# Eight cores, graph attention and a mixture of experts: fills, a moved root, W2's remainder ahead of Wo's, variances on GpSimd, another order of the last ticks

## The chip, the cores and the metric

The kernel runs on 8 cores of one Trainium2 chip. Each core holds 128 of the 1024 rows (nodes) of every batch and computes their part of the output; the cores don't talk to each other. The metric is the device time of the slowest core in microseconds (us).

## The reference

Eight batches of 1024 nodes with 128 features run through a graph attention layer and then through a dense mixture of 8 experts, each behind a layer norm and each added to its input.

```python
def gnn(x, adj, W, a):                       # x is the layer norm of the input
    h = jnp.einsum('bnd,od->bno', x, W)
    e = (h @ a_left)[:, :, None] + (h @ a_right)[:, None, :]
    e = jnp.where(e > 0, e, 0.2 * e)
    e = jnp.where(adj == 0, -1e9, e)
    return jnp.einsum('bij,bjd->bid', softmax(e), h)

def ffn(x, Wr, br, W1, b1, ..., Wo, bo):     # _bn(h) = g * (h - m) * rsqrt(v + 1e-3) + b
    w = softmax(jnp.mean(x, axis=0) @ Wr + br)
    h = relu(_bn(einsum('bfd,edh->bfeh', x, W1) + b1, ...))
    h = relu(_bn(einsum('bfeh,ehk->bfek', h, W2) + b2, ...))
    y = einsum('bfeh,ehd->bfed', h, Wo) + bo
    return einsum('bfed,fe->bfd', y, w)

x = x + gnn(layernorm(x), adj, W, a)
x = x + ffn(layernorm(x), ...)
```

The routing weights `w` come from the mean over all eight batches, so they can be had only when the attention of the last batch is done.

## The kernel before

Each engine has its own list of instructions, written out by hand; semaphores are the only tie between the lists. An engine goes through its list in order, so what stands behind a waiting instruction waits too.

**Attention.** One step of a loop per batch. VectorE takes the statistics of the features (`batch_stats`) and dot products (`node_sums`, `own_sum`), GpSimd turns them into reciprocal roots (`rstd`, a power of -0.5) and into normalised features (`scaled`, whose output is `xs`), TensorE makes the scores, VectorE (`scores`) and ScalarE the softmax, TensorE transposes the probabilities (`transpose_probs`) and multiplies them with `xs` (`attend`, line L950). `keep_warm(n)` issues n products of the unit matrix that nobody reads. Every two batches (a pair, q = 0 to 3) VectorE takes the statistics and the variances of the sum `x1` (`x1_statistics`, `x1_variance`), and GpSimd the root (`rstd2`, L402); from these follow the normalised `xn2` that the experts read. On GpSimd a root of `bn_s[:, 0:E]`, a factor of the first batch norm, stands behind batch 0's scores.

**Experts.** 16 units k: expert k mod 8 and half k div 8 of the core's 1024 tokens, 512 columns each. A unit has three layers on TensorE. Operands are split in a rounded part and a remainder (`_hi`, `_lo`, type fp32r), so that a layer takes three products: hi with hi, one remainder, the other remainder. The weights' remainders are made on GpSimd: `weights_lo` for W1, `second_weights_lo(i)` for the halves of W2, and `wo_lo` for Wo. `second_weights_lo(1)` is that of experts 0 to 3, as unit 8 and later read it.

For the units' own values, ScalarE does `relu1` (a1 from the bank), the rounding `round_a1` (`a_hi<-a`) and the cast of the gated value `round_gated` (`a_hi<-a_g`). VectorE does the remainder of a1, `remainder1` (`a_lo<-a,a_hi`, L757), the gate of layer 2's value with the routing weight (`a_g`, L734) and the remainder of the gated value, `remainder2` (`a_lo<-a_g,a_hi`, L765). The routing weights themselves are a chain of small operations on VectorE and ScalarE (`logits`, `logit_max`, `logit_off`, `route`), behind which TensorE transposes them into `route_b`.

From tick 6 on, TensorE does per tick layer 1 of unit `tick` (L1000 to L1002), layer 3 of the units whose turn it is (L1036, L1037, L1039; one unit per tick from tick 11 on, unit tick - 3), and layer 2 of unit tick - 1 (L1017 to L1025). The gate ends layer 2 and is what layer 3 reads, by way of cast and remainder. The last product of layer 3 is the one that waits for `remainder2`, the last of layer 2 for `remainder1`.

Of the kernel before, what the change touches and what calls it, by code (L numbers as in the profile page):

```python
# [32 lines left out]
def gat_moe(nc, front, x_pairs, adj, weights, out):  # L33
# [14 lines left out]
    with ctx:  # L48
# [208 lines left out]
        def await_xn2(eng, b):  # L257

            if b < B // 2:
                eng.wait_ge(xn2_ready, b + 1)  # L260
            else:
                eng.wait_ge(xn2_late_ready, b - B // 2 + 1)
# [19 lines left out]
        def cast_in(tick):  # L282

            return {7: [2, 3], 8: [4, 5, 6], 9: [7], 10: [8]}.get(tick, [tick - 2] if tick > 10 else [])
# [56 lines left out]
        def _(pool):  # L341
# [37 lines left out]
            def scaled(b):  # L379
                pool.wait_ge(n_rstd_ready, b + 1)  # L380

                if b >= XS_SLOTS:
                    pool.wait_ge(attT_psum, b - XS_SLOTS + 1)
                tt(xs[:, b % XS_SLOTS].rearrange("p (t e) d -> p t e d", e=2), pair_view(x_t[:, b % X_SLOTS]),  # L384
                   n_rstd[:, b % 3].rearrange("p (t e) -> p t e", e=2).unsqueeze(3).to_broadcast([P, TP, 2, D]),
                   ALU.mult).then_inc(xs_ready, 1)
# [10 lines left out]
                nc.gpsimd.tensor_scalar(neg_t2[:], bn_t[:, E:], -1.0, 1.0, ALU.mult, ALU.mult).then_inc(t2_step, 1)  # L397

            def rstd2(q):
                pool.wait_ge(x1_var_ready, q + 1)  # L400
                two = slice(2 * q, 2 * q + 2)
                tt(x1_rstd[:, two], x1_var[:, two], minus_half[:, 0:2], ALU.pow).then_inc(x1_rstd_ready, 1)  # L402

            def second_weights_lo(i):
                pool.wait_ge(w2_hi_ready, i + 1)
                tt(w2_lo[:, W2_PARTS[i]], w_raw[:, 1, W2_PARTS[i]], w2_hi[:, W2_PARTS[i]].bitcast(F32), ALU.subtract).then_inc(w2_lo_ready, 1)
# [15 lines left out]
            rstd(0)  # L422
            node_scores(0)
            own_score(0)
            tt(bn_s[:, 0:E], bn_t[:, 0:E], minus_half[:, 0:E], ALU.pow).then_inc(bn_step, 1)
            rstd(1)
            node_scores(1)
            own_score(1)
            scaled(0)
            for b in range(2, B + 1):  # L430
                if b < B:
                    rstd(b)
                    node_scores(b)
                    own_score(b)
                scaled(b - 1)
                if b == 3:
                    second_shifts()
                if b in (4, 6):
                    rstd2((b - 4) // 2)
# [19 lines left out]
            tt(shift_T[:], shift_T[:], bo_T, ALU.add).then_inc(shift_T_ready, 1)  # L459
            pool.wait_ge(wo_hi_ready, 1)  # L460
            await_xn2(pool, B - 1)
            tt(wo_lo[:], w_raw[:, 2], wo_hi[:].bitcast(F32), ALU.subtract).then_inc(wo_lo_ready, 1)
            pool.wait_ge(gate_ready, 4)
            second_weights_lo(1)

        @block.scalar
        def _(act):
# [143 lines left out]
            copy(route_b[:, 4:8].rearrange("p e f -> p (e f)"), bank[:, 5]).then_inc(rtb_ready, 1)  # L611
            relu2(4)
            for tick in range(6, UNITS):
                if tick > 10:
                    for k in cast_in(tick):
                        round_gated(k)
                relu1(tick)
                if tick == 6:
                    relu2(5)
                if tick in SPLIT2:  # L620
                    round_a1(tick)
                if tick <= 10:
                    for k in cast_in(tick):
                        round_gated(k)
                if tick == 8:
                    act.wait_ge(shift_psum, 1)
                    copy(shift[:], shift_ps).then_inc(shift_ready, 1)
                    act.wait_ge(routeT_psum, 1)
                    copy(routeT[:], routeT_ps).then_inc(routeT_ready, 1)
                if tick == 10:  # L630
                    act.wait_ge(yc_psum, 1)
                    copy(yc_T[:], yc_ps).then_inc(yc_ready, 1)

        @block.vector
        def _(dve):
# [50 lines left out]
            def x1_statistics(q):  # L686

                dve.wait_ge(x1_ready, 2 * q + 2)
                v.bn_stats(x1_stats[:, q].rearrange("p e n -> p (e n)"), x1[:, q].rearrange("p d e -> p (d e)")).then_inc(x1_stats_ready, 1)

            def x1_variance(q):
                dve.wait_ge(x1_stats_ready, q + 1)
                for e in range(2):
                    last = v.tensor_scalar(x1_var[:, 2 * q + e:2 * q + e + 1], x1_stats[:, q, e, 2:3], 1.0 / D, LN_EPS, ALU.mult, ALU.add)
                last.then_inc(x1_var_ready, 1)

            def x1_offset(q):

# [117 lines left out]
            for s in range(1, B):  # L816

                scores(s)
                if s + 2 < B:
                    batch_stats(s + 2, range(1))  # L820
                row_reciprocal(s - 1)
                if s in (6, 7):
                    tokens_lo(s - 6)
                if s == 6:
                    weights_hi()
                if s + 2 < B:
                    batch_stats(s + 2, range(1, TP))
                    node_sums(s + 2, range(1))
                    node_sums(s + 2, range(1, 5))
                    own_sum(s + 2)  # L830
                if s == B - 1:
                    normalise(2)
                residual(s - 1)
                if s == B - 1:
                    weights_scaled()
                if s + 2 < B:
                    node_sums(s + 2, range(5, T))
                if s in (2, 4, 6):
                    x1_statistics(s // 2 - 1)
                if s in (2, 4, 6):  # L840
                    x1_variance(s // 2 - 1)
                if s in (3, 5):
                    x1_offset((s - 3) // 2)
            row_reciprocal(B - 1)
# [1 line left out]
            last_weights_hi()  # L846
            residual(B - 1)
            x1_statistics(3)
            x1_variance(3)
            normalise(3)  # L850
            tokens_lo(3)

# [27 lines left out]
            remainder2(6)  # L880
            remainder1(9)
            remainder2(7)
            for k in range(8, LAST - 1):
                gate(k)
                if k == 8:
                    remainder1(10)
                if k >= 10:
                    remainder1(k + 1)
                remainder2(k)
            gate(LAST - 1)  # L890
            output(0, y_ready)
            last_gate()
# [4 lines left out]
        def _(pe):  # L897
# [27 lines left out]

            def keep_warm(n):
                for _ in range(n):
                    mm(bank[:, 5, 0:P], ident[:], ident[:], start=True, stop=True)  # L928

            def transpose_probs(b):  # L930
                pe.wait_ge(p_ready, b + 1)
# [153 lines left out]
            nc.tensor.transpose(bank[:, 4, 0:D], Wc[:], ident[:])  # L1085
            mm(bank[:, 4, D:2 * D], a_cols[:, 0:1].to_broadcast([P, P]), Wc[:], start=True, stop=True).then_inc(Wc_psum, 1)
            second_scales()
            keep_warm(1)

            row_scores(0)  # L1090
            keep_warm(7)
            for s in range(B):
                if s + 1 < B:
                    row_scores(s + 1)
                else:
                    layer1(0)
                if s >= 1:
                    project(s - 1)
                transpose_probs(s)
                if s in (4, 6):  # L1100
                    tokens((s - 4) // 2)
                if 2 <= s <= B // 2 + 1:
                    keep_x1(s - 2)
                if s in (3, 4, 5):
                    output_shifts(s - 3)
                if s == B - 1:
                    layer1(1)
                    tokens(2)
                    layer1(2)
                attend(s)  # L1110
# [77 lines left out]
```

## Time and profile before

| what | us |
|---|---|
| time, median of 2 runs | 97.79 (97.78 to 97.80) |
| profiled execution, its own time | 98.09 |
| its span, core 0, the slowest | 96.3 |
| spans of the other cores | 94.8 to 95.4 |
| PE (TensorE matmul) busy | 86.1 (89% of the span) |
| DVE (VectorE) busy | 77.7 (81%) |
| ACT (ScalarE) busy | 73.9 (77%) |
| POOL (GpSimd) busy | 54.5 (57%) |

The span runs from the first to the last instruction of one core in one profiled execution; what is left to the time of that execution lies around it. Busy shares are averages over the attention part and the experts, which have different limits, so the waits of each stretch have to be read, not the shares. Line numbers are those of the kernel before.

### The profile page before, as it was taken

The page shows a single profiled execution, that of the slowest core. Times are in us where ns is not written, and L with a number is a line of the kernel's source. Part 1 is how long each engine was busy: PE and PEld are TensorE (multiplying, and loading weights), DVE is VectorE, ACT ScalarE, POOL GpSimd, SP SyncE. Part 2 cuts the span into 40 slices and gives each one's busy share as a digit, 9 for nine tenths or more (in the row PEclk, how much of TensorE's full clock was granted, in tenths as well). Part 3 has the DMA queues.
Part 4 walks back from the last instruction along what each step waited for, and adds up shares of the span by engine and source line. Part 5 has one row for each costly group of instructions (what it writes and reads, how often), then busy time and mean ns, then how long its engine had stood idle before and what let it go on. Part 6 is the DMA issues. An engine that isn't in the chain of part 4 may idle for free.

```text
span 96.3 us, 1846 instructions; the slowest of 8 cores (94.8 to 96.3 us)
## 1 busy us (share of the span) xinstructions
PE 86.1 (89%) x522; PEld 71.3 (74%) x526; DVE 77.7 (81%) x289; ACT 73.9 (77%) x132; POOL 54.5 (57%) x76
## 2 busy tenths in 40 slices
PE   3993857868999999999999999999999999999980
PEld 3993856757987998989788866787566778578760
DVE  0339975999999999999686614489999987999990
ACT  5025789579997999899988986899988784998500
POOL 4358996999989999989998895800600000000000
PEclk9999999999999999999999999999999999999999
DMA  3999999999978991000000000000000000000023
GB/s 51 252 301 340 344 264 318 248 305 347 296 250 172 310 352 66 3 0 0 0 0 7 0 0 0 0 0 0 0 0 0 7 0 0 7 0 0 0 109 109
DMA packets 3322, 10.73 MB, mean 111 GB/s; under 512 B 368, under 2 KB 624, under 8 KB 3312
## 3 DMA queue, kind: packets, MB, share of 16 engines
q1 hardware_dynamic: 3312, 10.62, 36.2%
q8 instruction: 4, 0.07, 0.2%
q14 instruction: 6, 0.05, 0.2%
HBM read 10.09 MB, written 0.52 MB: 110 GB/s over the span
## 4 chain that ended last, share of the span: by engine, by line
DVE 36%; PE 31%; DMA 13%; issue 8%; ACT 7%; SPq 2%; DVEq 0%
DMA front_sb<-x_pairs 13%; DVE y_out L651 8%; DVE n_stats L645 7%; DVE score L674 6%; DVE a_g L734 5%; PE bank L950 4%; PE bank L1017 3%; PE bank L1039 3%; PE bank L1000 3%; PE bank L1002 2%; PE bank L1001 2%; PE bank L1036 2%; PE bank L1037 2%; PE bank L1022 2%; PE bank L1025 2%
## 5 line engine op out<-in xcount | busy, mean ns | idle before, releaser
L950 PE MATMUL bank<-probsT,xs 128*128 128x128 f32 x128 | 16.1, 279 | 1.3 <-ACT probsT L469 1.3
L950 PEld LDWEIGHTS bank<-probsT,xs 128*128 128x128 f32 x128 | 15.0, 192 | 2.2 <-issue 1.7
L384 POOL TENSOR_TENSOR xs<-front_sb,n_rstd 128x1024 f32<-128x1024 f32 x8 | 15.7, 1962 | 0.0
L651 DVE CUSTOM_DVE_ANT_0 y_out<-front_sb,wr_b 128x128 f32<-128x128 f32 x64 | 14.8, 287 | 0.0
L362 POOL TENSOR_TENSOR n_rstd<-n_var,minus_half 128x8 f32<-128x8 f32 x8 | 14.1, 1767 | 0.7
L645 DVE BATCH_NORM_STATS2 n_stats<-front_sb 128x6 f32<-128x256 f32 x32 | 11.7, 411 | 3.1 <-DMA front_sb<-x_pairs 3.1
L527 ACT ACTIVATE a<-bank,bn_t,bn_s 128x512 f32<-128x512 f32 x16 | 12.3, 771 | 2.0 <-PE bank L1002 1.9
L908 PE MATMUL bank<-ident,r_kept 128*128 128x128 f32 x64 | 9.6, 275 | 4.2 <-POOL r_kept L370 2.7
L496 ACT ACTIVATE probs<-score,neg_max 128x1024 f32<-128x1024 f32 x8 | 9.2, 1151 | 3.6 <-DVE neg_max L674 3.6
L908 PEld LDWEIGHTS bank<-ident,r_kept 128*128 128x128 f32 x64 | 7.3, 137 | 5.4 <-POOL r_kept L370 4.4
L487 ACT ACTIVATE slope_part<-bank,l_col 128x512 f32<-128x512 f32 x16 | 10.1, 688 | 0.5 <-PE bank L912 0.5
L477 ACT ACTIVATE mask<-adj_t,big 128x1024 bf16<-128x1024 int32 (+1 forms) x9 | 9.5, 1065 | 0.9 <-DMA adj_t<-adj 0.9
L674 DVE CUSTOM_DVE_ANT_0 score<-bank,slope_part 128x1024 f32<-128x1024 f32 x8 | 9.7, 1216 | 0.0
L469 ACT ACTIVATE a_hi<-a_g 128x512 fp32r<-128x512 f32 x12 | 7.4, 627 | 2.3 <-DVE a_g L734 1.8
L765 DVE TENSOR_TENSOR a_lo<-a_g,a_hi 128x512 fp32r<-128x512 f32 x12 | 8.1, 685 | 0.9 <-ACT a_hi L469 0.7
L469 ACT ACTIVATE probsT<-bank 128x512 f32<-128x512 f32 x16 | 8.7, 607 | 0.0
L937 PE MATMUL bank<-ident,probs 128*128 128x128 f32 x64 | 8.3, 273 | 0.0
L757 DVE TENSOR_TENSOR a_lo<-a,a_hi 128x512 fp32r<-128x512 f32 x11 | 7.6, 689 | 0.5 <-ACT a_hi L469 0.4
L1000 PE MATMUL bank<-xT_hi,w_hi 128*128 128x512 f32 x16 | 7.7, 481 | 0.0
L937 PEld LDWEIGHTS bank<-ident,probs 128*128 128x128 f32 x64 | 7.3, 141 | 0.1
L928 PE MATMUL bank<-ident 128*128 128x128 f32 x32 | 5.9, 353 | 1.6 <-POOL ident L347 1.6
L928 PEld LDWEIGHTS bank<-ident 128*128 128x128 f32 x32 | 5.5, 261 | 1.7 <-POOL ident L347 1.6
(137 smaller groups left out, 199.1 us busy)
## 6 DMA issues: line engine op xcount, KB each, us to landing
adj_t<-adj SPq DMA_DIRECT2D x8, 512.0 KB, 8.0
front_sb<-x_pairs SPq DMA_DIRECT2D x7, 512.0 KB, 11.1
w_raw<-weights SPq DMA_DIRECT2D x3, 512.0 KB, 8.6
front_sb<-front SPq DMA_DIRECT2D x1, 384.0 KB, 3.2
front_sb<-x_pairs SPq DMA_DIRECT2D x1, 256.0 KB, 5.4
out_T<-y_out SPq DMA_DIRECT2D x1, 256.0 KB, 2.0
out_T<-y_out SPq DMA_DIRECT2D x2, 128.0 KB, 1.8
```

Of the source, the lines that this page charges most:

```text
L362: tt(n_rstd[:, b % 3], n_var[:, b % 2], minus_half[:, 0:T], ALU.pow).then_inc(n_rstd_ready, 1)
L384: tt(xs[:, b % XS_SLOTS].rearrange("p (t e) d -> p t e d", e=2), pair_view(x_t[:, b % X_SLOTS]), n_rstd[:, b % 3].rearrange("p (t e) -> p ...
L469: return nc.scalar.activation(dst, src, ACT.Copy)
L527: nc.scalar.activation(a1[:, k % A1_SLOTS], bank[:, k % 2], ACT.Relu, bias=bn_t[:, e:e + 1], scale=bn_s[:, e:e + 1]).then_inc(a1_ready, 1)
L645: last = v.bn_stats(n_stats[:, b % 2, t], x_t[:, b % X_SLOTS, t * 2 * D:(t + 1) * 2 * D])
L651: return v.tensor_tensor_reduce(products, pair_view(x_t[:, b % X_SLOTS])[:, t // 2, t % 2], weights, 1.0, 0.0, ALU.mult, ALU.add, out)
L674: v.tensor_tensor_reduce(score[:, b % 2], rb, slope_part[:, b % 2], -(1.0 - SLOPE), 3e38, ALU.add, ALU.min, neg_max[:, b % 2:b % 2 + 1]).t ...
L908: mm(rb[:, t * P:(t + 1) * P], r_kept[:, b % 2, t:t + 1].to_broadcast([P, P]), ident[:], start=(t % 4 == 0), stop=False, is_transpose=True)
L928: mm(bank[:, 5, 0:P], ident[:], ident[:], start=True, stop=True)
L937: last = nc.tensor.transpose(bank[:, 2 + h, t * P:(t + 1) * P], probs[:, b % 2, q * P:(q + 1) * P], ident[:])
L950: last = mm(attT_ps, xs[:, b % XS_SLOTS, t], probsT[:, b % 2, t * P:(t + 1) * P], start=(t == 0), stop=(t == T - 1))
L1000: mm(bank[:, k % 2], w1_hi[:, cols], xT_hi[:, half(h)], start=True, stop=False)
```

## The change

Six edits. (1) The variances of a pair of `x1` move from VectorE (two instructions) to GpSimd (one, over both batches), ahead of the root in `rstd2`. (2) The root of `bn_s[:, 0:E]` moves from behind batch 0's scores to behind `scaled(0)`. (3) `second_weights_lo(1)` moves ahead of `wo_lo` and loses its wait for the fourth gate. (4) From tick 11 on, ScalarE casts the gated unit behind `relu1` and `round_a1`, not ahead of them. (5) VectorE's remainders and gates from unit 8 on stand in another order. (6) There are more products of the unit matrix: 5 for 1, 10 for 7, and 3 new ones behind the transposes of batch 0; they write other columns of their bank.

```diff
@@ gpsimd
             def rstd2(q):
+                two = slice(2 * q, 2 * q + 2)
+                pool.wait_ge(x1_stats_ready, q + 1)
+                nc.gpsimd.tensor_scalar(x1_var[:, two], x1_stats[:, q, :, 2:3].rearrange("p e n -> p (e n)"), D * LN_EPS, 1.0 / D, ALU.add,
+                                        ALU.mult).then_inc(x1_var_ready, 1)
                 pool.wait_ge(x1_var_ready, q + 1)
...
             own_score(0)
-            tt(bn_s[:, 0:E], bn_t[:, 0:E], minus_half[:, 0:E], ALU.pow).then_inc(bn_step, 1)
             rstd(1)
             node_scores(1)
             own_score(1)
             scaled(0)
+            tt(bn_s[:, 0:E], bn_t[:, 0:E], minus_half[:, 0:E], ALU.pow).then_inc(bn_step, 1)
...
             await_xn2(pool, B - 1)
+            second_weights_lo(1)
             tt(wo_lo[:], w_raw[:, 2], wo_hi[:].bitcast(F32), ALU.subtract).then_inc(wo_lo_ready, 1)
-            pool.wait_ge(gate_ready, 4)
-            second_weights_lo(1)
@@ scalar
             for tick in range(6, UNITS):
-                if tick > 10:
-                    for k in cast_in(tick):
-                        round_gated(k)
                 relu1(tick)
...
                     round_a1(tick)
-                if tick <= 10:
-                    for k in cast_in(tick):
-                        round_gated(k)
+                for k in cast_in(tick):
+                    round_gated(k)
@@ vector
                     x1_statistics(s // 2 - 1)
-                if s in (2, 4, 6):
-                    x1_variance(s // 2 - 1)
...
             x1_statistics(3)
-            x1_variance(3)
             normalise(3)
...
-            for k in range(8, LAST - 1):
-                gate(k)
-                if k == 8:
-                    remainder1(10)
-                if k >= 10:
-                    remainder1(k + 1)
-                remainder2(k)
+            gate(8)
+            remainder1(10)
+            remainder2(8)
+            gate(9)
+            for k in range(11, LAST):
+                remainder1(k)
+                remainder2(k - 2)
+                gate(k - 1)
+            remainder2(LAST - 2)
@@ tensor
-            keep_warm(1)
+            keep_warm(5)
 
             row_scores(0)
-            keep_warm(7)
+            keep_warm(10)
...
                 transpose_probs(s)
+                if s == 0:
+                    keep_warm(3)
```

GpSimd's list, its last rows, before. `x_rstd` is the root of the last pair, `shift_T` a small sum, `w_lo` of L406 the remainder of a half of W2, `wo_lo` that of Wo.

```order
L454 TENSOR_TENSOR xn_sum<-xn_sum,xn 128x128 x4
L410 TENSOR_TENSOR w_lo<-w_raw,w_hi 128x512
L406 TENSOR_TENSOR w_lo<-w_raw,w_hi 128x512
L402 TENSOR_TENSOR x_rstd<-x_var,minus_half 128x2
L459 TENSOR_TENSOR shift_T<-shift_T,front_sb 128x8
L462 TENSOR_TENSOR wo_lo<-w_raw,wo_hi 128x1024
L406 TENSOR_TENSOR w_lo<-w_raw,w_hi 128x512
```

The same rows of the changed kernel:

```order
L457 TENSOR_TENSOR xn_sum<-xn_sum,xn 128x128 x4
L413 TENSOR_TENSOR w_lo<-w_raw,w_hi 128x512
L409 TENSOR_TENSOR w_lo<-w_raw,w_hi 128x512
L402 TENSOR_SCALAR x_var<-x_stats 128x2
L405 TENSOR_TENSOR x_rstd<-x_var,minus_half 128x2
L462 TENSOR_TENSOR shift_T<-shift_T,front_sb 128x8
L409 TENSOR_TENSOR w_lo<-w_raw,w_hi 128x512
L466 TENSOR_TENSOR wo_lo<-w_raw,wo_hi 128x1024
```

The variance of the pair came in ahead of its root, and the last remainder of W2 now stands ahead of Wo's.

ScalarE's list from tick 9 on, before (`yc_T` is a small copy between the ticks):

```order
L527 ACTIVATE a<-bank,bn_t,bn_s 128x512
L469 ACTIVATE a_hi<-a 128x512
L469 ACTIVATE a_hi<-a_g 128x512
L527 ACTIVATE a<-bank,bn_t,bn_s 128x512
L469 ACTIVATE a_hi<-a 128x512
L469 ACTIVATE a_hi<-a_g 128x512
L469 ACTIVATE yc_T<-bank 128x128
L469 ACTIVATE a_hi<-a_g 128x512
L527 ACTIVATE a<-bank,bn_t,bn_s 128x512
L469 ACTIVATE a_hi<-a 128x512
L469 ACTIVATE a_hi<-a_g 128x512
```

The same ticks in the changed kernel:

```order
L529 ACTIVATE a<-bank,bn_t,bn_s 128x512
L471 ACTIVATE a_hi<-a 128x512
L471 ACTIVATE a_hi<-a_g 128x512
L529 ACTIVATE a<-bank,bn_t,bn_s 128x512
L471 ACTIVATE a_hi<-a 128x512
L471 ACTIVATE a_hi<-a_g 128x512
L471 ACTIVATE yc_T<-bank 128x128
L529 ACTIVATE a<-bank,bn_t,bn_s 128x512
L471 ACTIVATE a_hi<-a 128x512
L471 ACTIVATE a_hi<-a_g 128x512
```

Up to tick 10 nothing moved; from tick 11 on the gated cast stands behind the rounding of a1 of its tick.

VectorE's list from the gate of unit 8 on, before:

```order
L734 SCALAR_TENSOR_TENSOR a_g<-bank,neg_t,route_b 128x512
L757 TENSOR_TENSOR a_lo<-a,a_hi 128x512
L765 TENSOR_TENSOR a_lo<-a_g,a_hi 128x512
L734 SCALAR_TENSOR_TENSOR a_g<-bank,neg_t,route_b 128x512
L765 TENSOR_TENSOR a_lo<-a_g,a_hi 128x512
L734 SCALAR_TENSOR_TENSOR a_g<-bank,neg_t,route_b 128x512
L757 TENSOR_TENSOR a_lo<-a,a_hi 128x512
L765 TENSOR_TENSOR a_lo<-a_g,a_hi 128x512
L734 SCALAR_TENSOR_TENSOR a_g<-bank,neg_t,route_b 128x512
L757 TENSOR_TENSOR a_lo<-a,a_hi 128x512
L765 TENSOR_TENSOR a_lo<-a_g,a_hi 128x512
```

The same place in the changed kernel:

```order
L726 SCALAR_TENSOR_TENSOR a_g<-bank,neg_t,route_b 128x512
L749 TENSOR_TENSOR a_lo<-a,a_hi 128x512
L757 TENSOR_TENSOR a_lo<-a_g,a_hi 128x512
L726 SCALAR_TENSOR_TENSOR a_g<-bank,neg_t,route_b 128x512
L749 TENSOR_TENSOR a_lo<-a,a_hi 128x512
L757 TENSOR_TENSOR a_lo<-a_g,a_hi 128x512
L726 SCALAR_TENSOR_TENSOR a_g<-bank,neg_t,route_b 128x512
L749 TENSOR_TENSOR a_lo<-a,a_hi 128x512
L757 TENSOR_TENSOR a_lo<-a_g,a_hi 128x512
L726 SCALAR_TENSOR_TENSOR a_g<-bank,neg_t,route_b 128x512
```

Behind the gate of unit 9, every turn is now the remainder of a1 of unit k, that of the gated unit k - 2, and the gate of unit k - 1. Before, a turn was the gate of unit k, the remainder of a1 of unit k + 1 and that of the gated unit k.

## Rows read from the trace of the kernel before

**Rows 1.** The cores: span and mean granted TensorE clock.

```profile
core 0: 96.3 us, clock 0.999
```

**Rows 2.** The chain that ended last: start and length in us, what.

```profile
3.05 12.35 DMA front_sb<-x_pairs
...
48.90 2.02 PE bank L950 x16
```

**Rows 3.** Timeline of DVE and POOL, 28 to 34: start, length, engine, line, operation.

```profile
28.53 0.21 DVE L694 TENSOR_SCALAR x_var<-x_stats 128x1 f32<-128x1 f32 x2
...
29.61 1.90 POOL L384 TENSOR_TENSOR xs<-front_sb,n_rstd 128x1024 f32<-128x1024 f32 x1
...
31.18 0.48 DVE L651 CUSTOM_DVE_ANT_0 y_out<-front_sb,wr_b 128x128 f32<-128x128 f32 x1
31.59 0.28 DVE L651 CUSTOM_DVE_ANT_0 y_out<-front_sb,wr_b 128x128 f32<-128x128 f32 x1
...
32.20 0.20 POOL L352 TENSOR_SCALAR n_var<-n_stats 128x8 f32<-128x8 f32 x1
...
32.47 1.76 POOL L362 TENSOR_TENSOR n_rstd<-n_var,minus_half 128x8 f32<-128x8 f32 x1
```

**Rows 4.** Timeline of POOL and DVE, 56 to 64; brackets: idle before, and releaser.

```profile
56.65 1.27 POOL L406 TENSOR_TENSOR w_lo<-w_raw,w_hi 128x512 fp32r<-128x512 f32 x1
...
58.48 0.71 POOL L402 TENSOR_TENSOR x_rstd<-x_var,minus_half 128x2 f32<-128x2 f32 x1 [0.56 <-DVE x_var L694]
...
59.98 2.37 POOL L462 TENSOR_TENSOR wo_lo<-w_raw,wo_hi 128x1024 fp32r<-128x1024 f32 x1 [0.61 <-DVE xn L708]
...
62.13 0.25 DVE L858 TENSOR_SCALAR logit_off<-logits,logit_max 128x8 f32<-128x8 f32 x1
...
62.94 0.23 DVE L862 TENSOR_SCALAR route<-route_e,route_rcp 128x8 f32<-128x8 f32 x1
...
63.08 0.42 DVE L749 CAST a_hi<-a 128x512 fp32r<-128x512 f32 x1
```

**Rows 5.** `logit_off` by tile, core 0 then core 4: ns min/median/max, start.

```profile
L858 DVE TENSOR_SCALAR logit_off<-logits,logit_max x1: 249/249/249, 62.1 to 62.1; 128x8 f32<-128x8 f32 x1
...
L858 DVE TENSOR_SCALAR logit_off<-logits,logit_max x1: 233/233/233, 60.7 to 60.7; 128x8 f32<-128x8 f32 x1
```

**Rows 6.** Timeline of POOL, DVE and PE, 68 to 75.

```profile
68.08 1.67 POOL L406 TENSOR_TENSOR w_lo<-w_raw,w_hi 128x512 fp32r<-128x512 f32 x1 [5.74 <-DVE a_g L734]
68.52 1.78 DVE L734 SCALAR_TENSOR_TENSOR a_g<-front_sb,neg_t,route_b 128x512 f32<-128x512 f32 x1
...
73.60 0.40 PE L1037 MATMUL bank<-a_hi,wo_lo 128*128 128x512 f32 x1
...
74.09 0.50 PE L1039 MATMUL bank<-a_lo,wo_hi 128*128 128x512 f32 x1
```

**Rows 7.** Timeline of PE, ACT and DVE in tick 10.

```profile
76.87 0.40 PE L1002 MATMUL bank<-xT_lo,w_hi 128*128 128x512 f32 x1
...
77.31 0.78 ACT L527 ACTIVATE a<-bank,bn_t,bn_s 128x512 f32<-128x512 f32 x1 [0.75 <-PE bank L1002]
...
78.12 0.63 ACT L469 ACTIVATE a_hi<-a 128x512 fp32r<-128x512 f32 x1
...
78.79 0.69 DVE L757 TENSOR_TENSOR a_lo<-a,a_hi 128x512 fp32r<-128x512 f32 x1 [0.42 <-ACT a_hi L469]
...
79.39 0.69 DVE L765 TENSOR_TENSOR a_lo<-a_g,a_hi 128x512 fp32r<-128x512 f32 x1
```

**Rows 8.** Timeline of DVE and PE in tick 12.

```profile
82.77 0.69 DVE L757 TENSOR_TENSOR a_lo<-a,a_hi 128x512 fp32r<-128x512 f32 x1
...
82.89 0.47 PE L1022 MATMUL bank<-a_hi,w_hi 128*128 128x512 f32 x1
...
83.52 0.50 PE L1025 MATMUL bank<-a_lo,w_hi 128*128 128x512 f32 x1
...
83.86 0.39 PE L1000 MATMUL bank<-xT_hi,w_hi 128*128 128x512 f32 x1
```

More of the change, by code:

```diff
@@ L399, in rstd2 @@
             def rstd2(q):
+                two = slice(2 * q, 2 * q + 2)
+                pool.wait_ge(x1_stats_ready, q + 1)
+                nc.gpsimd.tensor_scalar(x1_var[:, two], x1_stats[:, q, :, 2:3].rearrange("p e n -> p (e n)"), D * LN_EPS, 1.0 / D, ALU.add,
+                                        ALU.mult).then_inc(x1_var_ready, 1)
                 pool.wait_ge(x1_var_ready, q + 1)
-                two = slice(2 * q, 2 * q + 2)
                 tt(x1_rstd[:, two], x1_var[:, two], minus_half[:, 0:2], ALU.pow).then_inc(x1_rstd_ready, 1)
@@ L689, in x1_statistics @@
                 v.bn_stats(x1_stats[:, q].rearrange("p e n -> p (e n)"), x1[:, q].rearrange("p d e -> p (d e)")).then_inc(x1_stats_ready, 1)
[L691 to L695, printed above, removed]
             def x1_offset(q):
@@ L927, in keep_warm @@
                 for _ in range(n):
-                    mm(bank[:, 5, 0:P], ident[:], ident[:], start=True, stop=True)
+                    mm(bank[:, 5, P:2 * P], ident[:], ident[:], start=True, stop=True)
             def transpose_probs(b):
```

## The prediction

> **What bounds the kernel now.** I read the cores first, then the chain of waits, then the timeline of each engine where the change touches it. Core 0 is the slowest, and its TensorE was granted nearly the full clock [rows 1], so more filling of gaps has no clock to win. The profiled execution took 98.09 us, of which 96.3 are the span and 1.79 lie around it; the median of the runs without a profile is 97.79, and I add my differences to that one.
>
> The chain has four parts. Up to 15.40 it is one transfer: the features of batch 2 land then (3.05 + 12.35) [rows 2]. From there to about 40 it is VectorE's queue, to 48.9 ScalarE's, and from 48.90 the chain runs on TensorE [rows 2], which from there to the end has hardly a gap: a split product takes one step of 0.23 us. What interrupts it is the routing weights (VectorE, 61.3 to 63.2), two waits for remainders of gated units at 70.96 and 74.09 [rows 6] and one set of waits at 82.89 [rows 8]. So a term of the sum counts only where it moves one of these.
>
> **Fills and the first root.** The added ident products (4, 3 and 3) and the moved root of `bn_s` stand ahead of 16.9 us. On core 0 nothing of batch 2 can start before the transfer of 15.40 [rows 2], and the root now runs in GpSimd's wait for it. The three fills behind batch 0's transposes end about when the attention of batch 0 may start. I take 0, bounds 0 to +0.1.
>
> **Variances on GpSimd.** VectorE loses two instructions per pair, 0.21 us together, 0.24 with their gap [rows 3]. Pair 0's gain does not survive: the first dot after the statistics already took 0.48 instead of 0.28, since it ended only when GpSimd's `xs` of 29.61 did [rows 3]; 0.24 earlier it waits 0.24 longer. GpSimd pays a tensor_scalar and a semaphore, 0.27 from start to start (32.20 to 32.47) [rows 3]. Its next `xs` therefore ends 0.27 later, which holds the next first dot, and pair 1's gain is lost against that. Pair 2's gain lies in a stage where TensorE sets the time. In the loop I count +0.04, bounds -0.24 (a gain kept) to +0.3.
>
> GpSimd itself falls behind: three times 0.27 ahead of 58 us, 0.81, of which I estimate that a wait of GpSimd on the way swallows a fifth: some 0.64 late, and a fourth 0.27 makes 0.91. Its slack before the last root is 0.56 [rows 4]. So the last `xn2` ends 0.35 late. I take that TensorE has something else to do for that long, so it costs nothing there; but what GpSimd does next starts 0.35 late.
>
> **W2's remainder moved ahead of Wo's.** Before, the second half of W2's remainder ran from 68.08, and the gate behind it took 1.78 us instead of some 0.7, because VectorE's gate (two inputs in SBUF) waited out GpSimd's instruction [rows 6]. That 1.04 goes. It shows on TensorE as the waits of 70.96 and 74.09, the second of which is shown: 0.49 from the second to the third product, where 0.23 is normal [rows 6], and 0.1 more than that step behind it; with the first, by the same count, they cost 0.61. That is the most to be won.
>
> In exchange the remainder of W2 (its first half took 1.27) stands ahead of Wo's (2.37) [rows 4]. Wo's ended at 62.35. Now the two start at 59.98 + 0.35, and Wo's ends at 60.33 + 1.27 + 2.37 = 63.97. VectorE's first operation behind that with its input and output in SBUF is the small subtraction `logit_off` at 62.13 [rows 4]. The question is whether it is held. Its rows say yes: it took 249 ns on core 0 and 233 on core 4 [rows 5], while `route`, the same kind and shape with GpSimd idle, took 0.23 [rows 4]. On core 0 it ended 0.03 after Wo's remainder did (62.38 against 62.35) [rows 4]. So I take it as held until 63.99, against 62.38: 1.61 late. The bounds are 0 (not held) and 1.9 (GpSimd later still by 0.3).
>
> By the Trainium skill, page "SBUF — State Buffer", section "Who interferes with whom", GpSimd shares a port pair with VectorE, a tensor_scalar between SBUF operands can take that pair, and whoever starts first keeps it for its whole instruction, the other being fully blocked. By that rule `logit_off` waits out Wo's remainder and the sum is the one below; by a reading of 249 ns as its plain length it would be that of the second case.
>
> With `route` 1.61 late, TensorE stands still about as long in front of the transposes of the routing weights at 63.2; it has only what waits behind them. From 64.8 it then runs without the two waits: by its own products the layer 1 of unit 10, at 76.41 before, starts at 76.41 + 1.61 - 0.61 = 77.41; worked through tick by tick with the steps above, 77.35. **Term: +0.94.**
>
> **The new order of ticks 11 to 16.** Here ScalarE now does relu1, round_a1, then the cast of the gated unit; VectorE does remainder1(k), remainder2(k-2), gate(k-1). This very sequence stands once in the trace, at tick 10, so its steps can be read off. From the last product of layer 1 (76.87) to relu1 (77.31) 0.44, to the rounding of a1 (78.12) 0.81, to VectorE's remainder1 (78.79) 0.67, to remainder2 (79.39) 0.60 [rows 7]. From a remainder to the product that reads it, 0.75 (82.77 to 83.52), and from that product to the next 0.34 (83.86) [rows 8]. With t the start of layer 1 of unit k (its last product is at t + 0.46), the third product of layer 3 for unit k-2 can start at t + 0.46 + 0.44 + 0.81 + 0.67 + 0.60 + 0.75 = t + 3.73. TensorE reaches it, dense, one tick of nine products and five further products later: 14 x 0.231 = t + 3.23. It waits 0.50, and the next product starts 0.34 after, 0.1 more than the usual step. At tick 10 this did not show because that tick has twelve products.
>
> Not every tick pays: a wait in one gives slack to the next. With tick 11 at 79.20 as before, the ticks 13, 14 and 15 start at 83.91, 85.99 and 88.63, against 83.36, 85.44 and 87.52 without waits. Tick 16 has no layer 1 ahead of layer 3; there gate(13) starts at 89.56, its cast 0.78 later, remainder2 0.66 after that, so the last split product waits until 91.73 and the final layer 2 starts at 92.06 instead of 90.83. Waits of 1.77 in all take the place of those of 0.54 around 82.89 to 83.86 [rows 8], which do go, since a1 is now rounded early. **Term: +1.23**, bounds -0.54 (no new wait) to +1.5 (each step 0.1 longer).
>
> **The sum.** 97.79 + 0 + 0.94 + 1.23 = 99.96, so 100.0 (the loop's 0.04 is inside the 0.94). By the same sum the span would be 98.5 and the profiled execution 100.3.
>
> **The rivals.** (1) `logit_off` is not held. Then the cast of a1 at 63.08 [rows 4] is the first to wait for 63.97; VectorE is 0.89 late at its gates and gets 1.04 back at 68.5, and TensorE arrives at unit 10 about where it was (+0.04). 97.79 + 0.04 + 1.23 = 99.06. For it: 16 ns are a thin witness. Against it: the spread goes with the distance to GpSimd's end. (2) The new order pays: remainder2 is in time at ticks 11 to 16 and the waits of 82.89 are simply gone. The point that decides is the sum of steps above: it must be 3.23 or less instead of 3.73, which needs ScalarE or VectorE half a microsecond faster than at tick 10. Then 97.79 - 0.54 + 0.94 = 98.19, or, with `logit_off` free too, 97.79 - 0.54 + 0.04 = 97.29, not slower than before. Against it: tick 10 was measured with the same instructions. (3) GpSimd falls further behind, because VectorE's long operations hold its sums more often than the four pairs' 0.27 alone tells: 0.3 more at the last `xn2` adds 0.3 to the route and 0.1 or 0.2 where TensorE then waits for `xn2` itself, some 100.4. (4) The first root, moved, is still running when the next statistics come, and the attention of batch 1 begins late; then the loop keeps it, at most the root's own length. Against it: GpSimd waits there for the transfer of 15.40 [rows 2] in any case; I give it nothing of its own.
>
> **How the numbers follow.** Forecast 0.50, (1) 0.22, (2) 0.12 for 98.19 and 0.08 for 97.29, (3) 0.08. A range from 98.0 to 100.5 holds the forecast nearly whole, (1) and the first half of (2), and with what of (3) lies below its end 0.8 or a little more. About 2%, 1.96 us, is what a measurement of this kernel can tell from no change: slower than 99.75. The forecast lies just above that; with some 0.3 us of doubt in its two terms I give it 0.66 of its half, with (3) 0.41 for slower. No case reaches 95.83; faster 0.01, the same 0.58.
>
> **What would show it.** In the changed kernel's trace: `logit_off` over 1 us long and ending with Wo's remainder; TensorE idle some 1.6 us before the transposes of the routing weights; the gate behind 68 us back at 0.7; no wait of layer 2 of unit 11, but waits of layer 3's third product for the remainders of units 9, 11 and 13, each about half a microsecond; the first dots behind the statistics still held by `xs`. The prediction is wrong if `logit_off` stays at 0.25, or if layer 3 runs dense from tick 12 on.

## The result, and the profile after

| | before | changed |
|---|---|---|
| time, median | 97.47 us (97.01 to 97.8, 10 runs) | 100.44 us (100.2 to 101.0, 11 runs) |
| ratio, 95% interval | | 1.0314 (1.0285 to 1.0343) |
| span of the slowest core, profiled execution | 96.3 us | 98.6 us |

The changed kernel is slower by 3.1%, 3.06 us by the ratio. The forecast was 2.17 above a median of 97.79. Over 10 runs the median of before is 97.47, so the size that has to be explained is 3.06. Ratios, here and below, leave out the few executions of either kernel that ran in a slower state, while medians hold all of them.

The cores of the changed kernel stand close together, at 97.8 to 98.6 us. Before, core 0 was 0.9 us behind the next one (96.3 against 95.4).

```profile
core 0: 98.2 us, clock 1.000
...
core 4: 98.6 us, clock 0.999
core 5: 98.2 us, clock 0.996
```

The clock has nothing to do with it: every core of both profiles was granted 0.995 of it or more. Where the time went is read from the starts of the same few instructions on all eight cores, as steps from one to the next; the table has the median of the eight cores in us.

| from ... to (start) | before | changed | difference |
|---|---|---|---|
| first to second score on VectorE | 5.00 | 4.38 | -0.62 |
| second to third score | 4.71 | 5.36 | +0.65 |
| third to fourth score | 5.27 | 5.03 | -0.24 |
| fourth to eighth score | 20.03 | 20.22 | +0.19 |
| eighth score to GpSimd's last `x_rstd` | 9.81 | 10.30 | +0.49 |
| last `x_rstd` to `logits` | 3.25 | 2.97 | -0.28 |
| `logits` to `route` | 1.21 | 2.71 | +1.50 |
| `route` to relu1 of unit 10 | 14.38 | 13.83 | -0.55 |
| relu1 of unit 10 to that of unit 15 | 12.30 | 12.27 | -0.03 |
| relu1 of unit 15 to the last output sum | 3.64 | 4.98 | +1.34 |

The differences come to 2.45. The first score itself started 0.39 later, at 12.74 for 12.35 on the median core, but that is not shown to belong to the change: in the runs below that lack the added products of the unit matrix it lies anywhere from 12.38 to 13.00.

**The routing weights.** The timeline of GpSimd and VectorE in the changed kernel, core 4, answers to [rows 4].

```profile
58.31 0.20 POOL L402 TENSOR_SCALAR x_var<-x_stats 128x2 f32<-128x2 f32 x1
58.59 0.71 POOL L405 TENSOR_TENSOR x_rstd<-x_var,minus_half 128x2 f32<-128x2 f32 x1
...
60.08 1.29 POOL L409 TENSOR_TENSOR w_lo<-w_raw,w_hi 128x512 fp32r<-128x512 f32 x1 [0.60 <-issue]
61.32 2.36 POOL L466 TENSOR_TENSOR wo_lo<-w_raw,wo_hi 128x1024 fp32r<-128x1024 f32 x1
...
61.77 0.16 DVE L845 TENSOR_REDUCE logit_max<-logits 128x1 f32<-128x8 f32 x1
61.96 1.75 DVE L847 TENSOR_SCALAR logit_off<-logits,logit_max 128x8 f32<-128x8 f32 x1
...
64.28 0.23 DVE L851 TENSOR_SCALAR route<-route_e,route_rcp 128x8 f32<-128x8 f32 x1
```

Wo's remainder ends at 63.68, `logit_off` at 63.71: the small subtraction took 1.75 us where it had taken 0.25 [rows 5]. TensorE waits 1.39 for `route` in front of its transposes, and from then on runs without the two waits of [rows 6]; the gate that had taken 1.78 is at its plain length again:

```profile
64.57 1.09 PE L1121 MATMUL bank<-ident,route 128*128 128x128 f32 x8 [1.39 <-DVE route L851]
...
69.80 0.74 DVE L726 SCALAR_TENSOR_TENSOR a_g<-front_sb,neg_t,route_b 128x512 f32<-128x512 f32 x1
...
74.71 0.40 PE L1028 MATMUL bank<-a_hi,wo_lo 128*128 128x512 f32 x1
74.94 0.43 PE L1030 MATMUL bank<-a_lo,wo_hi 128*128 128x512 f32 x1
75.21 0.40 PE L1027 MATMUL bank<-a_hi,wo_hi 128*128 128x512 f32 x1
```

**The late ticks.** Layer 1 of unit 11, the remainders of its tick and layer 3 of unit 9, core 4; they answer to [rows 7, 8].

```profile
80.00 0.39 PE L991 MATMUL bank<-xT_hi,w_hi 128*128 128x512 f32 x1
...
80.89 0.78 ACT L529 ACTIVATE a<-bank,bn_t,bn_s 128x512 f32<-128x512 f32 x1 [0.64 <-PE bank L993]
81.70 0.63 ACT L471 ACTIVATE a_hi<-a 128x512 fp32r<-128x512 f32 x1
82.24 0.62 ACT L471 ACTIVATE a_hi<-a_g 128x512 fp32r<-128x512 f32 x1
...
82.36 0.69 DVE L749 TENSOR_TENSOR a_lo<-a,a_hi 128x512 fp32r<-128x512 f32 x1 [0.81 <-ACT a_hi L471]
82.97 0.68 DVE L757 TENSOR_TENSOR a_lo<-a_g,a_hi 128x512 fp32r<-128x512 f32 x1
...
82.53 0.39 PE L993 MATMUL bank<-xT_lo,w_hi 128*128 128x512 f32 x1
83.00 0.47 PE L1027 MATMUL bank<-a_hi,wo_hi 128*128 128x512 f32 x1
83.31 0.40 PE L1028 MATMUL bank<-a_hi,wo_lo 128*128 128x512 f32 x1
83.71 0.50 PE L1030 MATMUL bank<-a_lo,wo_hi 128*128 128x512 f32 x1
84.05 0.39 PE L1013 MATMUL bank<-a_hi,w_hi 128*128 128x512 f32 x1
```

From t = 80.00 the last product of layer 3 starts at t + 3.71; worked out were t + 3.73, and t + 3.23 if nothing waited. TensorE waits twice, for the cast (83.00) and for the remainder (83.71). For unit 11 the last product starts at 88.47, again 3.73 behind its t of 84.74. At the end it is unit 13:

```profile
91.37 0.39 PE L1016 MATMUL bank<-a_lo,w_hi 128*128 128x512 f32 x1
91.98 0.48 PE L1027 MATMUL bank<-a_hi,wo_hi 128*128 128x512 f32 x1 [0.22 <-ACT a_hi L471]
92.29 0.39 PE L1028 MATMUL bank<-a_hi,wo_lo 128*128 128x512 f32 x1
92.61 0.50 PE L1030 MATMUL bank<-a_lo,wo_hi 128*128 128x512 f32 x1
```

**The early part.** Here the forecast had put 0. GpSimd and VectorE of the changed kernel on core 5:

```profile
12.79 1.90 POOL L384 TENSOR_TENSOR xs<-front_sb,n_rstd 128x1024 f32<-128x1024 f32 x1
14.65 1.80 POOL L432 TENSOR_TENSOR bn_s<-bn_t,minus_half 128x8 f32<-128x8 f32 x1
16.42 0.29 POOL L352 TENSOR_SCALAR n_var<-n_stats 128x8 f32<-128x8 f32 x1
16.79 1.64 POOL L362 TENSOR_TENSOR n_rstd<-n_var,minus_half 128x8 f32<-128x8 f32 x1
...
18.80 1.90 POOL L384 TENSOR_TENSOR xs<-front_sb,n_rstd 128x1024 f32<-128x1024 f32 x1
...
18.12 1.06 DVE L643 BATCH_NORM_STATS2 n_stats<-front_sb 128x6 f32<-128x256 f32 x3
19.10 1.76 DVE L649 CUSTOM_DVE_ANT_0 y_out<-front_sb,wr_b 128x128 f32<-128x128 f32 x1
```

And the same place before, on core 4, where it went otherwise than on core 0:

```profile
13.54 1.92 POOL L384 TENSOR_TENSOR xs<-front_sb,n_rstd 128x1024 f32<-128x1024 f32 x1
15.43 0.24 POOL L352 TENSOR_SCALAR n_var<-n_stats 128x8 f32<-128x8 f32 x1
...
17.90 1.90 POOL L384 TENSOR_TENSOR xs<-front_sb,n_rstd 128x1024 f32<-128x1024 f32 x1
...
18.79 1.05 DVE L645 BATCH_NORM_STATS2 n_stats<-front_sb 128x6 f32<-128x256 f32 x3
19.76 0.27 DVE L651 CUSTOM_DVE_ANT_0 y_out<-front_sb,wr_b 128x128 f32<-128x128 f32 x1
```

On core 4 GpSimd went from `xs` to the variance of batch 2 without a gap: the features were there. The moved root stands exactly between the two. So the next `xs` starts 0.9 later (18.80 against 17.90), and VectorE's first dot of batch 3, which before had begun as `xs` ended, is now held by it: 1.76 instead of 0.27. The hold differs by core. In the changed kernel the dot takes 1.76 or 1.77 on three cores, 1.26 on one and 0.40 to 0.63 on three; core 4 has none, as its first score came only at 13.88 and GpSimd was idle for 0.31 behind the root.

### The profile page after: what moved, and what is told of

Read it like the earlier page. It is cut to its first block, busy times and chain, and to the rows that moved or that the text cites. A ratio compares the mean times of both kernels' runs of the same rounds, so it can differ in the third digit from the quotient of the medians.

```text
span 98.6 us, 1885 instructions; the slowest of 8 cores (97.8 to 98.6 us)
## 1 busy us (share of the span) xinstructions
PE 88.7 (90%) x546; PEld 73.1 (74%) x546; DVE 77.9 (79%) x281; ACT 74.4 (75%) x132; POOL 55.1 (56%) x80
## 4 chain that ended last, share of the span: by engine, by line
PE 38%; DVE 35%; DMA 9%; ACT 6%; POOL 5%; issue 2%; SPq 1%; DVEq 0%; POOLq 0%; ACTq 0%
DVE y_out L649 10%; DMA adj_t<-adj 9%; DVE n_stats L643 8%; DVE score L672 7%; POOL xs L384 4%; PE bank L941 4%; PE bank L991 3%; PE bank L993 3%; PE bank L992 3%; PE bank L1030 3%; PE bank L1027 3%; PE bank L1008 3%; PE bank L1028 2%; PE bank L1016 2%; PE bank L1013 2%
## 5 line engine op out<-in xcount | busy, mean ns | idle before, releaser
L649 DVE CUSTOM_DVE_ANT_0 y_out<-front_sb,wr_b 128x128 f32<-128x128 f32 x64 | 15.5, 298 | 0.0
L919 PE MATMUL bank<-ident 128*128 128x128 f32 x52 | 8.3, 323 | 1.6 <-POOL ident L347 1.6
L919 PEld LDWEIGHTS bank<-ident 128*128 128x128 f32 x52 | 7.8, 235 | 1.6 <-POOL ident L347 1.6
L903 PE MATMUL bank<-mask,neg_ident 128*128 128x512 bf16 x16 | 6.1, 380 | 1.7 <-ACT mask L479 1.6
```

The costliest lines, as they stand in the source:

```text
L649: return v.tensor_tensor_reduce(products, pair_view(x_t[:, b % X_SLOTS])[:, t // 2, t % 2], weights, 1.0, 0.0, ALU.mult, ALU.add, out)
L919: mm(bank[:, 5, P:2 * P], ident[:], ident[:], start=True, stop=True)
```

## The experiments

**One edit at a time, on the kernel before.** `b_root` has only the moved root:

```diff
             own_score(0)
-            tt(bn_s[:, 0:E], bn_t[:, 0:E], minus_half[:, 0:E], ALU.pow).then_inc(bn_step, 1)
...
             scaled(0)
+            tt(bn_s[:, 0:E], bn_t[:, 0:E], minus_half[:, 0:E], ALU.pow).then_inc(bn_step, 1)
```

> The kernel before with only the first root of bn_s moved behind batch 0's features. Theory A (the root stands on GpSimd in front of batch 2's root where most cores did not wait for the transfer): the third score starts 5.4 us or more after the second instead of 4.71 on most cores, the first dot of batch 3 is held well over 1 us by xs, and the time is 0.6 to 0.9 us longer than before. Theory B (the root is hidden in the wait for the transfer, the loss of the early part comes from the fills or the variances): within 0.2 us of before.

Ratio 1.0043 (1.0019 to 1.0068), some +0.42 us. First to second score 4.37 instead of 5.00, second to third 5.91 instead of 4.71, every later step as before. That is theory A's mechanism: the root costs where it went, and wins only half of that where it came from. Its size is less than the 0.6 to 0.9 that A expected. The second to third score spreads from 5.04 to 6.19 over the cores: where the first score was late, the root found a gap. The dot of batch 3 is held on all eight, for 0.62 to 1.76; on core 5:

```profile
18.65 1.90 POOL L384 TENSOR_TENSOR xs<-front_sb,n_rstd 128x1024 f32<-128x1024 f32 x1
...
18.94 1.76 DVE L651 CUSTOM_DVE_ANT_0 y_out<-front_sb,wr_b 128x128 f32<-128x128 f32 x1
```

`b_order` has only edits (4) and (5) of the change, the order on ScalarE and VectorE.

> The kernel before with only the new order of ScalarE's casts and VectorE's remainders and gates in the last ticks. Theory A (the gated remainder waits behind the remainder of a1 of its tick, the loss appears at the end, and it does not depend on when the experts begin): relu1 of the last unit about as before, from it to the last output 4.9 to 5.0 us instead of 3.64, time 1.2 to 1.4 us longer. Theory B (the loss came from the later start of the experts in the changed kernel, whose remainders then collide): under 0.5 us longer, the end 3.7 to 4.1 us.

Ratio 1.0134 (1.01 to 1.0169), +1.31 us; relu1 of unit 10 to unit 15 12.27, from there to the last output 4.98. Theory A: the loss does not depend on when the experts begin.

`b_w2` has only edit (3), W2's remainder ahead of Wo's.

> The kernel before with only the second half of W2's remainder moved ahead of Wo's, without its wait. Theory A (logit_off is held until GpSimd's Wo remainder ends): logit_off 1.4 to 1.6 us long and ending with it, from logits to route 2.4 to 2.6 us instead of 1.21, from route to the relu of unit 10 0.5 to 0.6 less than 14.38, time 0.7 to 0.9 us longer. Theory B (in the changed kernel it was held only because GpSimd was late by the variances): logit_off 0.25 us, the casts behind route are held instead, time within 0.3 us of before.

Ratio 1.0065 (1.0028 to 1.0101), +0.63 us; `logit_off` 1.48, `logits` to `route` 2.44, `route` to unit 10 13.81. Theory A; the time lies just below its 0.7 to 0.9.

```profile
L857 DVE TENSOR_SCALAR logit_off<-logits,logit_max x1: 1478/1478/1478, 61.0 to 61.0; 128x8 f32<-128x8 f32 x1
```

`b_var` has only edit (1), the variances.

> The kernel before with only the variances of x1 on GpSimd. Theory A (VectorE keeps the gain of pair 0, GpSimd's lateness takes it back at the later pairs): third to fourth score 5.03 us instead of 5.27, then +0.2 and +0.2 to +0.3 up to the routing weights, time 0 to +0.3 us. Theory B (GpSimd's lateness holds VectorE at each xs and the route too): +0.6 us or more.

Ratio 1.0042 (1.0015 to 1.0068), +0.41 us, above theory A's 0 to +0.3 and below B's +0.6; the interval reaches into both. The steps up to `logits` are those of the changed kernel, +0.16 in all, and 0.28 more came where I had not looked: Wo's remainder, now later, holds `logit_off` for 0.53 here too.

```profile
L858 DVE TENSOR_SCALAR logit_off<-logits,logit_max x1: 529/529/529, 60.6 to 60.6; 128x8 f32<-128x8 f32 x1
```

`b_fills` has only edit (6).

> The kernel before with only the added products of the unit matrix. Theory A (they run while TensorE waits in any case): every step from the first score to the last output as before, time within 0.2 us of before. Theory B (they stand in front of the scores of batch 0 or 1, or of the attention of batch 0, and explain the early part): first or second score 0.3 us later, time 0.3 us longer or more.

Ratio 1.0030 (0.9989 to 1.0072): the interval includes no change, and neither theory is shown. Behind the first score the steps are as before on the median core. The first score itself started at 12.88 (12.08 to 13.68 over the cores) against 12.35 (12.12 to 13.26), but it came at 12.95 in `b_w2` and at 13.00 in `b_tick`, which have none of the added products.

The five together, 0.42 + 1.31 + 0.63 + 0.41 + 0.29, are 3.06, what the whole change costs. The last of them is not clear of zero, and each has some 0.25 to 0.4 either way, so that the sum comes out so exactly is luck.

**The hold, taken apart in the changed kernel.** `a_split` makes Wo's remainder of four instructions:

```diff
-            tt(wo_lo[:], w_raw[:, 2], wo_hi[:].bitcast(F32), ALU.subtract).then_inc(wo_lo_ready, 1)
+            for i in range(4):
+                piece = slice(i * E * P // 4, (i + 1) * E * P // 4)
+                tt(wo_lo[:, piece], w_raw[:, 2, piece], wo_hi[:, piece].bitcast(F32), ALU.subtract).then_inc(wo_lo_ready, 1)
...
-                pe.wait_ge(wo_lo_ready, 1)
+                pe.wait_ge(wo_lo_ready, 4)
```

> The changed kernel with Wo's remainder in four pieces of 256 columns, each an instruction of its own of some 0.6 us. Theory A (one GpSimd instruction holds the small subtraction until that instruction's end): logit_off at most 0.65 us long instead of 1.75, perhaps a second small operation held for up to 0.6; from logits to route 1.6 to 2.3 us instead of 2.71; time 0.4 to 1.0 us shorter than the changed kernel, 99.4 to 100.0. Theory B (logit_off waits for Wo's remainder as a whole or for something else): logit_off still 1.7 us or more, no change of time.

100.11 us, ratio to before 1.0265 (1.0235 to 1.0296). `logit_off` 0.80, then `route` 0.80; `logits` to `route` 1.76. Theory A; the pieces were longer than I took them for, 2.80 us for the four instead of 2.36, so each held a little longer. Of the 0.95 won up to the start of `route`, 0.56 is lost behind it, since `route` itself is held now.

```profile
61.05 2.80 POOL L468 TENSOR_TENSOR wo_lo<-w_raw,wo_hi 128x256 fp32r<-128x256 f32 x4
...
L849 DVE TENSOR_SCALAR logit_off<-logits,logit_max x1: 796/796/796, 61.7 to 61.7; 128x8 f32<-128x8 f32 x1
...
L853 DVE TENSOR_SCALAR route<-route_e,route_rcp x1: 803/803/803, 63.1 to 63.1; 128x8 f32<-128x8 f32 x1
```

`a_neg` takes the held instruction away:

```diff
-            act.wait_ge(lg_step, 3)
-            nc.scalar.activation(route_e[:], logit_off[:], ACT.Exp, accum_out=route_sum[:]).then_inc(re_ready, 1)
+            act.wait_ge(lg_step, 2)
+            nc.scalar.activation(route_e[:], logits[:], ACT.Exp, bias=logit_max[:, 0:1], scale=-1.0, accum_out=route_sum[:]).then_inc(re_ready, 1)
...
-            v.scalar_tensor_tensor(logits[:], logits_ps, 1.0 / B, br_b, ALU.mult, ALU.add).then_inc(lg_step, 1)
+            v.scalar_tensor_tensor(logits[:], logits_ps, -1.0 / B, br_b, ALU.mult, ALU.subtract).then_inc(lg_step, 1)
             dve.wait_ge(lg_step, 1)
-            v.reduce_max(logit_max[:], logits[:], AX_X).then_inc(lg_step, 1)
-            dve.wait_ge(lg_step, 2)
-            v.tensor_scalar(logit_off[:], logits[:], logit_max[:], None, ALU.subtract).then_inc(lg_step, 1)
+            v.tensor_reduce(logit_max[:], logits[:], AX_X, ALU.min).then_inc(lg_step, 1)
```

> The changed kernel without the small subtraction: VectorE takes the logits negated and their minimum, ScalarE's exponential takes that minimum as its bias. Theory A (GpSimd's Wo remainder holds the first VectorE operation of that kind that comes, whichever it is): the small product route, of the same kind, is now the one that is held, over 1 us long, until Wo's remainder ends; from logits to the end of route some 2.5 us instead of 2.95; time 0.3 to 0.5 us shorter than the changed kernel plus up to 0.4 that lay behind the held operation, 99.5 to 100.1. Theory B (only the subtraction was held, by what it reads): route 0.25 us, 1.9 us shorter, near 98.5.

99.52 us, ratio 1.0203 (1.0148 to 1.0258). Theory A: the hold moved to `route`, which ends at 63.24, Wo's remainder (60.83 + 2.38) at 63.21. From `logits` to the end of `route` it is 2.15, shorter than the 2.5 that I expected, since the held operation is now the last of the chain.

```profile
60.83 2.38 POOL L466 TENSOR_TENSOR wo_lo<-w_raw,wo_hi 128x1024 fp32r<-128x1024 f32 x1
...
62.26 0.98 DVE L849 TENSOR_SCALAR route<-route_e,route_rcp 128x8 f32<-128x8 f32 x1
```

`a_rootback` has the root in its old place, all else as changed.

> The changed kernel with the first root of bn_s back behind batch 0's scores. Theory A (xs of batch 1 came 0.9 us late behind the moved root and held VectorE's first dot of batch 3): that dot takes 0.3 us again, the third score starts 4.71 us after the second, the last root of the loop stays as late as with the variances alone, time 0.3 to 0.6 us shorter than the changed kernel, near 100.0. Theory B (in the changed kernel the root costs nothing, the variances and fills do): same as the changed kernel within 0.15 us.

100.49 us, ratio 1.0292 (1.0247 to 1.0336). The trace does what A says: second to third score 4.71 on the median core, no held dot. The time says nothing, its six runs go from 99.58 to 101.7. The start of the third score on the median core says more, over all the kernels that were run: it is 22.67 to 22.76 in the four with the moved root (the changed one, `b_root`, `a_split`, `a_neg`) and 21.88 to 22.30 in the ten with the root in its old place. Two of these ten have the added products of the unit matrix, `a_rootback` with 22.07 and `b_fills` with 22.17, so it is the root that makes the third score late, and not the fills.

**The order's halves.** `b_act` has only edit (4), ScalarE's half.

> The kernel before with only ScalarE's half of the new order (relu1, rounding, then the cast), VectorE's list as before. Theory A (the cast behind the rounding makes the gated remainder late whatever VectorE's order is; by the chain of steps 0.44, 0.81, 0.57, 0.66 and the gate behind each remainder, every tick pays about half a microsecond): 2.0 to 2.6 us longer than before, more than with both halves. Theory B (VectorE's new order is what costs, ScalarE's half by itself takes the wait at tick 12 away): 0 to 0.5 us shorter than before.

Ratio 1.0250 (1.0194 to 1.0305), +2.4 us: the half costs more than the whole (13.25 and 4.84 in the last two steps). Theory A. VectorE's half by itself was not run.

**Another order.** `b_tick` turns the chain of steps to use, with three exchanges on the kernel before:

```diff
             remainder2(6)
-            remainder1(9)
+            gate(8)
             remainder2(7)
-            for k in range(8, LAST - 1):
+            remainder1(9)
+            remainder2(8)
+            gate(9)
+            remainder1(10)
+            remainder2(9)
+            for k in range(10, LAST - 1):
                 gate(k)
-                if k == 8:
-                    remainder1(10)
-                if k >= 10:
-                    remainder1(k + 1)
+                remainder1(k + 1)
                 remainder2(k)
@@ scalar
+                if tick == 10:
+                    round_gated(8)
                 if tick in SPLIT2:
                     round_a1(tick)
-                if tick <= 10:
+                if tick < 10:
                     for k in cast_in(tick):
                         round_gated(k)
```

> The kernel before with another order of ticks 9 to 11: on VectorE gate 8 ahead of the remainder of unit 7 and of a1 of unit 9, gate 9 ahead of the remainder of a1 of unit 10; on ScalarE the cast of unit 8 ahead of the rounding of a1 of unit 10. Theory A (the wait of layer 2 of unit 11 comes from ScalarE's cast of unit 9, which waits for gate 9 and holds relu1 of unit 11; an earlier gate 9 frees it): no wait of layer 2 of unit 11, time 0.3 to 0.6 us shorter than before. Theory B (another wait takes its place): within 0.2 us of before.

97.21 us, ratio 0.9958 (0.9926 to 0.9990), 0.41 us less than before. Theory A, and faster than both kernels, by little. Layer 2 of unit 11 runs without its wait (in [rows 8] 0.63 from the first to the third product):

```profile
81.25 0.39 PE L1026 MATMUL bank<-a_hi,w_hi 128*128 128x512 f32 x1
81.48 0.39 PE L1027 MATMUL bank<-a_hi,w_lo 128*128 128x512 f32 x1
81.71 0.39 PE L1029 MATMUL bank<-a_lo,w_hi 128*128 128x512 f32 x1
```

`c1` adds to it what `a_neg` changed.

> The kernel before with the other order of ticks 9 to 11 and without the small subtraction (logits negated, minimum, the exponential's bias). If each does what it did or should by itself: no wait of layer 2 of unit 11 (0.3 to 0.5 us), the chain of the routing weights 0.4 us shorter, time 96.5 to 96.9, faster than both kernels. Otherwise what is saved at the routing weights is waited for behind them: near 97.2.

97.09 us, ratio 0.9958 (0.9918 to 0.9998): no better than without it. The exponential found ScalarE at relu1 of a unit until 60.71, so the routing weights were ready only 0.04 us earlier in the chain (1.40 from `logits` to the end of `route` instead of 1.44).

```profile
60.03 0.78 ACT L527 ACTIVATE a<-bank,bn_t,bn_s 128x512 f32<-128x512 f32 x1 [0.32 <-PE bank L1004]
60.71 0.29 ACT L605 ACTIVATE route_e<-logits,logit_max 128x8 f32<-128x8 f32 x1
```

`c2` adds to `c1` W2's last remainder in four pieces.

> As the kernel with the other ticks and without the subtraction, and W2's last remainder in four pieces of 128 columns, behind the same wait. If one GpSimd instruction holds a gate until its own end, pieces of some 0.35 us leave VectorE to go between them: the gate near 68 us 0.7 to 1.1 us long instead of 1.78, 0.2 to 0.5 us shorter than with one piece. If VectorE is held by each piece in turn: the gates behind it take the rest, same time within 0.15 us.

97.02 us, ratio 0.9939 (0.9897 to 0.9980), the same as `c1` within what the runs tell. The gate near 68 took 0.95, but two of the three remainders behind it were held in turn (0.94 and 0.95 for 0.69), and the last product of a layer 3 still comes 0.66 behind the one before it, where 0.23 is normal. GpSimd paid as well: its four pieces took 3.44 us in all, where the one instruction had taken 1.67 [rows 6].

## Why the prediction was right and where it was wrong

**Fills and the first root: wrong, and it is the step that failed.** It was put at 0, bounds 0 to +0.1, because "the root now runs in GpSimd's wait for it". That wait was core 0's, 1.02 long. Its second score came 6.10 after its first, against 4.40 to 5.12 on the others, and that made it the slowest core. Core 5 waited 0.36; the other six had their features and went from `xs` to batch 2's variance without a gap, as core 4 shows. The time is that of the slowest core, but the slowest core of one execution is not that of the next: in the executions of the kernel before that ran beside `b_root` each of the eight cores was the slowest at least once. So what a change costs on the seven others comes to bear. The root measured +0.42 by itself; rival (4) named it and gave it nothing. For the fills +0.29 was measured, which is not clear of zero, and the third score shows nothing of them.

**Variances: the loop nearly right by luck of two errors, the size too low.** Pair 0's gain did not survive, as forecast: the fourth score came 0.24 sooner behind the third and the fifth 0.22 later behind the fourth, with the first dot held for 0.74 instead of 0.49. Pair 1, put at nothing, cost 0.24 from the fifth to the sixth score. Pair 2's gain, put at nothing too, was kept, 0.22 from the seventh to the eighth. These two cancel. The last root came some 0.45 late (forecast 0.35), of which 0.28 came back before `logits`. Up to there it is +0.16 against +0.04. What was missing stands behind: a GpSimd late by a few tenths holds `logit_off` even without edit (3).

**W2's remainder: right.** `logit_off` held until Wo's remainder ends (1.61 late, measured +1.50 from `logits` to `route`), the two waits gone (-0.61, measured -0.55). With the variances the forecast had +0.94; by themselves they measured 0.41 + 0.63 = 1.04. By the Trainium skill, page "SBUF — State Buffer", section "Who interferes with whom", VectorE and GpSimd share a port pair, and whichever starts first keeps it for its whole instruction; the trace agrees, with 1.75 us for one instruction of Wo's remainder and 0.80 for a quarter of it; a small root on GpSimd did not hold VectorE so (last section), and there the measurement decides. The same section has `tensor_reduce` out of this on this chip, and `logit_max` took its 0.16 in the middle of Wo's remainder.

**The new order: right.** t + 3.71 for t + 3.73, waits for units 9, 11 and 13, +1.31 for +1.23. Only the place of the wait is a little off: part of it stands ahead of the first product already, for the cast. Rival (2) is out: no tick was in time that the sum of steps said would not be.

**The chances.** With 58% on a change within 2% the text leaned the wrong way: the likeliest time lay only 0.2 us above the bound, and everything that was left out of it (the root above all) lay on the same side. Rivals (1) and (2) needed 0.42 between them, and one row each, the length of `logit_off` and tick 10, spoke against them. The forecasts of the span, 98.5, and of the profiled execution, 100.3, came out at 98.6 and 100.36, and that is luck: their sum began with core 0's 96.3, which is about as much too high for the other cores as the sum left out.

## What to carry to other kernels

Read the place of an edit on several cores before calling it hidden; a wait that the slowest core of one execution has, and most others have not, is no cover. When an instruction of GpSimd moves, list VectorE's instructions with operands in SBUF that will meet it at the new time, small ones on a critical chain first. A new order in a pipeline can be summed from steps read at one place where that order already stands; reading the waits in the same way then led to an order that pays, if only 0.41 us.

## What was not expected of the hardware

Not all of GpSimd's instructions hold a dot. While the root of 128x8 ran (14.65 to 16.45 on core 5) the dots took their usual 0.28 and it was the root that stretched, 1.80, where `n_rstd` of the same shape took 1.64 with no dot beside it; under `xs` of 128x1024 the dot waited to the end, 1.76 for 0.28, while the statistics beside it took 1.06 for 1.05. Whether the size or the operation makes the difference was not tried. And cutting a GpSimd instruction in four cost 0.44 us (2.80 for 2.36).
